# Later parts of VectorE's per-batch work placed behind the fill copies in an attention and expert kernel

**Trace summary.** How to read it: one execution, slowest core, us unless ns; L and a number is a source line. 1 busy time by engine, 2 the same in 40 slices (tenths; PEclk the granted TensorE clock), 3 DMA queues, 4 the chain that set the end, 5 groups by cost and what they waited for, 6 DMA issues and landing times.

```text
span 1343.0 us, 58622 instructions
## 1 busy us (share of the span) xinstructions
PE 1218.9 (91%) x24462; PEld 1068.6 (80%) x24463; DVE 884.0 (66%) x2518; ACT 705.0 (52%) x1707; POOL 321.5 (24%) x461
## 2 busy tenths in 40 slices
PE   6899999999999999999999999988779999999990
PEld 5688788878887887888788788777668999999880
DVE  6888768768877787777777778657463334334335
ACT  5666466555646655655666476445334444444440
POOL 4000111111111111111111112222442445444440
PEclk9999999999999999999999999988898999999995
DMA  6000000000000000000000000011136777777669
GB/s 226 2 4 8 11 12 13 11 11 13 14 11 12 13 14 10 14 13 11 11 13 12 10 14 15 17 42 41 58 85 214 239 247 252 250 249 235 233 217 378
DMA packets 59943, 109.40 MB, mean 81 GB/s; under 512 B 9072, under 2 KB 30192, under 8 KB 59728
## 3 DMA queue, kind: packets, MB, share of 16 engines
q1 hardware_dynamic: 49216, 82.80, 18.1%
q0 software_dynamic: 9216, 19.19, 4.3%
q10 hardware_dynamic: 1296, 4.19, 0.8%
HBM read 28.94 MB, written 24.58 MB: 40 GB/s over the span
## 4 chain that ended last, share of the span: by engine, by line
PE 71%; DVE 15%; issue 5%; DMA 4%; ACT 2%; another core or an unknown queue 1%; SPq 1%; POOL 0%; ACTq 0%; DVEq 0%; POOLq 0%
PE bank L1233 9%; PE bank L1235 8%; PE bank L1407 8%; PE bank L1234 7%; PE bank L1520 7%; PE bank L1333 6%; PE bank L1385 5%; PE bank L1370 5%; PE bank L1359 4%; PE bank L1272 3%; PE bank L1319 3%; DVE qs L843 2%; DVE ks L843 2%; DVE A L898 2%; PE bank L1396 2%
## 5 line engine op out<-in xcount | busy, mean ns | idle before, releaser
L1202 DVE TENSOR_TENSOR aT<-bank,aT 128x256 f32<-128x256 f32 (+1 forms) x216 | 85.7, 419 | 181.0 <-ACT aT L764 175.9
L498 POOL COPY xn<-meta 128x2 f32<-128x2 f32 x128 | 24.2, 189 | 703.1 <-PE bank L1370 432.9
L599 POOL DMA_INDIRECT expert_rows<-yt,wdi x144 | 139.1, 966 | 171.9 <-ACT yt L770 142.3
L1233 PE MATMUL bank<-xTh,Wh 128*128 128x256 f32 x512 | 152.4, 298 | 0.6 <-DVE xs L837 0.6
L637 ACT ACTIVATE kn<-bank 128x512 f32<-128x512 f32 x128 | 69.5, 595 | 154.2 <-PE bank L1319 154.1
L655 ACT ACTIVATE qs<-qs,cvec 128x128 f32<-128x128 f32 x480 | 146.0, 394 | 0.2 <-DVE cvec L890 0.2
L1234 PE MATMUL bank<-xTh,Wl 128*128 128x256 f32 x512 | 145.6, 284 | 0.0
L1235 PE MATMUL bank<-xTl,Wh 128*128 128x256 f32 x512 | 145.6, 284 | 0.0
L1233 PE MATMUL bank<-xtTh,cw 128*128 128x256 f32 (+1 forms) x432 | 135.1, 313 | 5.6 <-DVE xtTl L948 3.5
L502 POOL DMA_INDIRECT sorted_tokens<-xn,slot x128 | 124.2, 971 | 53.6 <-POOL xn L498 49.8
L1407 PEld LDWEIGHTS bank<-WoT,numT 128*128 128x128 f32 x1024 | 124.1, 196 | 15.8 <-issue 13.6
(11 more groups left out here) (216 smaller groups left out, 2815.1 us busy)
## 6 DMA issues: line engine op xcount, KB each, us to landing
cw<-guh SPq DMA_DIRECT2D x73, 352.0 KB
cw<-gul SPq DMA_DIRECT2D x73, 352.0 KB
xt<-sorted_tokens SPq DMA_DIRECT2D x73, 132.0 KB
er<-expert_rows SPq DMA_DIRECT2D x15, 512.0 KB, 8.1
xa<-in_x SPq DMA_DIRECT2D x8, 512.0 KB, 11.3
out<-xa ACTq DMA_DIRECT2D x7, 512.0 KB, 8.4
gu<-in_gate_up_w SPq DMA_DIRECT2D x8, 352.0 KB, 3.2
expert_rows<-yt,wdi POOLq DMA_INDIRECT x144
```

Source lines behind the costliest of these rows:

```text
L599: pool.indirect_dma_start(ys_d, bass.IndirectOffsetOnAxis(ap=wdi[:, q:q + 1], axis=0), yt[:, q, :], None).then_inc(f_sc[q], 16)
L1202: last = dve.tensor_tensor(a_, bank[1 + FT * s + t][0:k, W:2 * W], a_, ALU.mult)
L1233: pe.matmul(dst, ah, bh, start=start, stop=False)
```

**Starting point.**

| | us |
|---|---|
| median of 3 runs | 1263.11 (1262.0 to 1263.94) |
| span of the profiled execution | 1343.0 |
| of it: start and batch 0's preparation | 0 to 63 |
| eight batches through the attention | 63 to 1006 |
| loop over expert tiles | 1006 to 1310 |
| final sum | 1310 to 1343 |
| busy in the span: PE, DVE, ACT, POOL | 1218.9, 884.0, 705.0, 321.5 |

**Reference program.**

```
xn   = layernorm(x)
q,k,v = heads(xn @ Wq.T), heads(xn @ Wk.T), heads(xn @ Wv.T)
q,k  = q / max_n |q_n|,  k / max_n |k_n|            # per batch and head
num  = cumsum(v) + q . cumsum(k v^T);   den = 1..n + q . cumsum(k)
att  = (num / den) @ Wo.T + bo
idx, w = top2(softmax(xn @ router_w)),  w / sum(w)
ffn  = sum over the 2 experts: w * (silu(xn @ gate) * (xn @ up)) @ down
out  = x + att + ffn
```

**Patch.**

`values_parts` and `place_rows` are each cut in two. What frees a bank stays where it was (the sums' first part, the rank's sum); the rest, `values_rest` and `place_rest`, goes behind the four copies of the same chunk. So do `add_bias`, `chunk_stats`, `batch_stats`, `values_before` and `batch_scale`. In c6 `batch_scale` comes ahead of `values_rest`. In the last batch's c0 the choice of experts goes behind the two masks. No instruction is added or removed, and the lists of the other engines stay as they are.

```diff
@@ values_parts
                 part = VC[:, b % 2, :, 0:DH]
-                yf, sf = yv[:].rearrange("p h e -> p (h e)"), pbank("VC", b)[:]
                 link(dve.tensor_copy(part, src))
...
                 dve.sem_inc(e_vcf, 1)
+
+            def values_rest(b):
+                part = VC[:, b % 2, :, 0:DH]
                 link(dve.tensor_copy(part, yv[:]))
                 link(dve.scalar_tensor_tensor(yv[:], part, negf[:, 1:2], yv[:], ALU.mult, ALU.add))
                 dve.tensor_copy(part, yv[:]).then_inc(e_vc, 1)
@@ place_rows
                 dve.tensor_tensor(run[:], src[:, E:2 * E], run[:], ALU.add).then_inc(e_rk, 1)
+
+            def place_rest(b):
+                cs = slice(b * CB, (b + 1) * CB)
                 link(dve.tensor_tensor(incl[:], incl[:], t8[:].unsqueeze(2).broadcast_to([P, E, CB]), ALU.add))
@@ the loop over chunks
                     x_lo(G + 1)
-                    values_before(b + 1)
                 if c > 0:
                     attended(g - 1)
                 if g + 1 < C:
                     state(g + 1)
                 if c == 6 and more:
                     values_parts(b + 1)
-                if c == 0 and not more:
-                    choose_first(b)
-                    choose_second()
                 if c == 0:
                     mask(g + 1)
                 if c < CB - 2:
                     mask(g + 2)
+                if c == 0 and not more:
+                    choose_first(b)
+                    choose_second()
                 if c == rank_at(b):
                     place_rows(b)
+                if more:
+                    if c > 0:
+                        norm_max(G - 1 + c % 2, 1 - c % 2)
+                    for f in range(4):
+                        copy_fill(G, 4 * (c % 2) + f)
+                    if c % 2 == 0:
+                        logits_out(G)
+                if c == 5 and more:
+                    values_before(b + 1)
+                if b < B - 2 and c == 6:
+                    batch_scale(b + 2)
+                if c == 6 and more:
+                    values_rest(b + 1)
+                if c == rank_at(b):
+                    place_rest(b)
                 if c == 0:
                     add_bias(b)
...
-                if b < B - 2 and c == 6:
-                    batch_scale(b + 2)
                 if more:
-                    if c > 0:
-                        norm_max(G - 1 + c % 2, 1 - c % 2)
-                    for f in range(4):
-                        copy_fill(G, 4 * (c % 2) + f)
-                    if c % 2 == 0:
-                        logits_out(G)
                     if c == 1:
```

More of the change, by code:

```diff
@@ L989, in place_rows @@
                 dve.wait_ge(a_r, b + 1)
-                cs = slice(b * CB, (b + 1) * CB)
                 src = pbank("R", b)
@@ L1093, in _ @@
                     values_parts(0)
+                    values_rest(0)
                 norm_max(j, 0)
```

**Predicted.** TensorE was taken as the bound, waiting at L1351 for VectorE. Terms 2.8 + 7.7 + 2.4 + 2.7 = 15.6 us, scaled 14.7, gave 1248.4; 1246.8 unscaled with c3's upper bound. Forecast 1247.5 us, range 1239 to 1258.

**After the run.** Faster: a run takes 0.84% less time than it did.

The changed kernel takes 1252.66 us (median of 4 runs, 1248.76 to 1253.93); the kernel before took 1262.55 beside it (4 runs, 1261.12 to 1263.94). The ratio is 0.9916, with a 95% interval of [0.9893, 0.9938], that is 10.6 us less (7.8 to 13.5). Forecast were 1247.5 us and a gain of 15.6; the time lies in the range, and the gain is two thirds of the forecast.

The account below looks back on a forecast made before the run.

Parts of the forecast that it names:

- What bounds the kernel: TensorE is the bound; work on VectorE wins only TensorE's waits at L1351, the first matmul of each `heads_from` half.
- c0: Bias and statistics behind the copies end one TensorE wait: 0.5 us in five batches, 0.25 in the first, 2.8 in all.
- c3: The rank's later part behind the copies ends both TensorE waits ahead of c4: 1.1 us a batch, 7.7 in all.
- seven batches at 1.1: In c3, both waits (0.5 + 0.6 us) were counted as won in each of seven batches, 7.7 us.
- the other moves: zero: Scan of sums in c5, statistics in c1, c2 and their second part in c4 move where L1351 has no wait: zero.
- c6: Value sums and scales behind the copies; VectorE becomes the path, so 0.4 us in six batches, 2.4 in all.
- The last batch: Masks ahead of the choice of experts let TensorE go on some 2 us sooner: 2.7 us, bounds 0 and 3.5.
- The scale of 0.94: The whole sum, in the long profile's microseconds, was scaled once by 1263/1343 = 0.94: 15.6 us became 14.7.
- Smaller: Rival C: moved work ahead of `heads` delays the outer products, giving back TensorE's win: 6.0 us scaled, 1257; chance 0.16.
- slower: Rival E: copies paced by fills, moved work delays `heads` in c3 and c6: 8 us lost, 1270; chance 0.05.
- Larger: Rival B: all waits go, c6 too, and the last batch gains by full clock: 22 us scaled, 1241; chance 0.12.
- No change: Rival D: an ordinary run may lack the short waits, or a missing buffer takes their place: 1263; chance 0.10.

Follow-up runs that it names:

- single runs: Each part moved alone, against the kernel before: rank 1257.75 us; bias, statistics and scan of sums 1258.01; c6's sums and scales 1261.56; last batch's choice 1264.14.
- kernel with the sums in c7: Changed kernel, with the value sums' later part moved from c6 to c7, between state and mask: 1248.16 us, against 1251.24 for the changed kernel.
- second profile: From a rerun of the unchanged kernel with no edit: 1263.89 us, ratio 1.0006; this profile spans 1262.2 us.
- last run: On top of the value sums' later part in c7, the last batch's bias moved from its c0 to its c5: 1248.56 us, ratio 0.9876.

**Why the prediction was right, and where it was too large.**

**What bounds the kernel: right.** The waits of L1351 went, and TensorE is faster in c0, c3 and c6, the three chunks that end in them, by 11.0 to 11.2 us, which is what the clock shows. That this is near the sum of the waits, 12.1, is in part chance: a wait of 0.42 us costs 0.6 between the starts, so more than 12.1 was freed, and 3.9 came back as the wait for the squares. The Trainium skill's rule of too few buffers ("Perfetto Trace Analysis", Optimization Strategy), which stood against the change, does not hold here: the changed kernel has the same eight banks, and the gap that repeated is gone.

**c0: right.** In the first batch 0.33 us went, and 0.38 to 0.58 in those of batches 1 to 5 that have no "issue" wait there, for 0.25 and 0.5. The sum of 2.6 to 2.7 against 2.8 says less, as it scatters by about 1 us: moved alone, c0 gave 1.4 and 1.7 by the distances and 2.3 by the clock. The 0.71 us of VectorE's idle ahead of `heads` takes up the moved work: in one batch of the changed kernel 0.19 is left.

**c3: the mechanism right, the size too large**, 5.7 us against 7.7. VectorE in c3 of one batch, changed kernel (start us, us, instruction):

```profile
566.14 0.17 DVE L994 TENSOR_TENSOR run<-bank,run 128x8 f32<-128x8 f32 x1
566.22 0.68 DVE L854 TENSOR_REDUCE mx<-bank 128x2 f32<-128x512 f32 x1
566.82 2.81 DVE L843 COPY qs<-bank 128x512 f32<-128x512 f32 x4
569.54 0.21 DVE L998 TENSOR_TENSOR incl<-incl,t 128x64 f32<-128x64 f32 x1
...
572.17 0.48 DVE L810 BATCH_NORM_STATS2 bns<-xa 128x6 f32<-128x128 f32 x2
572.57 0.24 DVE L908 RECIPROCAL rden<-bank 128x4 f32<-128x4 f32 x2
...
574.81 0.88 DVE L917 TENSOR_TENSOR num<-bank,rden 64x256 f32<-64x256 f32 x2
```

The maximum follows the rank's sum directly, and `heads` of c4 follows the moved work without idle time, as forecast. TensorE at the same place, first the unchanged kernel, then the changed one:

```profile
577.79 0.71 PE L1396 MATMUL bank<-ident,num 64*128 64x64 f32 x16
578.98 0.30 PE L1351 MATMUL bank<-VC,sel 64*64 64x260 bf16 x4 [0.48 <-issue]
...
580.17 0.30 PE L1351 MATMUL bank<-VC,sel 64*64 64x260 bf16 x4 [0.42 <-DVE qs L843]
...
585.41 1.17 PE L1385 MATMUL bank<-vaug,kn 64*64 64x65 f32 x64
```

```profile
568.83 0.71 PE L1407 MATMUL bank<-ident,num 64*128 64x64 f32 x16
569.47 0.30 PE L1362 MATMUL bank<-VC,sel 64*64 64x260 bf16 x4
...
570.07 0.28 PE L1362 MATMUL bank<-VC,sel 64*64 64x260 bf16 x4
...
575.48 1.17 PE L1396 MATMUL bank<-vaug,kn 64*64 64x65 f32 x64
```

The halves start 0.60 apart instead of 1.19. From the transposes to the outer products it is 6.65 us instead of 7.62, so 0.97 of the 1.1 was won in this batch. The outer products wait for nothing, but not by the forecast's margin: `heads` ends at 575.69, 0.21 after they have started. The forecast had them wait for all of `heads`; in the code `outer` waits for one bank after the other. The term that was mis-sized is "seven batches at 1.1". Only five of the seven have the first wait: batch 1 has none, and in batch 6, which makes no statistics, its gap is 0.10 us. By batch the gain was 1.13, 0.41, 0.95, 0.98, 0.95, 0.73, 0.58. The forecast took one batch for all; that one batch in seven lacks the first wait stood in its own rows, 12 "issue" waits, six of them c6's.

In the same place "the other moves: zero" hid a part: c3's statistics alone end the first wait. They have no gain of their own beside the rank's, since either is enough to free that bank: by the distances c3 gives 5.6 us with the rank alone, 2.2 with the statistics alone and 5.7 with both, so some 2 us count twice. The times of the single runs exceed the whole in the same way (6.1, 5.3, 2.9 and -0.5, together 13.8, against 10.6 and 12.0), though by no more than their intervals allow.

**c6: right**, 0.46 us in each of six batches for 0.4. VectorE and TensorE from c6 to c7, changed kernel:

```profile
499.20 0.43 DVE L876 CAST VC<-yv 128x512 bf16<-128x512 f32 x1
499.55 0.24 DVE L908 RECIPROCAL rden<-bank 128x4 f32<-128x4 f32 x2
```

```profile
497.01 0.30 PE L1362 MATMUL bank<-VC,sel 64*64 64x260 bf16 x4
...
497.61 0.28 PE L1362 MATMUL bank<-VC,sel 64*64 64x260 bf16 x4
...
505.99 1.06 PE L1283 MATMUL bank<-sq,nsel 128*32 128x512 f32 x8 [1.25 <-ACT sq L631]
```

The halves are 0.60 apart, so both waits are gone. But `heads` now follows the last cast without the 0.71 us of idle, and the squares, which need the query copies behind `heads`, are waited for 1.25 us instead of 0.60. The kernel with the sums in c7 shows the other side: with 1.6 us of VectorE's work out of that stretch, the gain is 1.09.

**The last batch: wrong**, no gain by the clock, 1.8 us at most, against 2.7. The first step held: with the masks ahead, TensorE's wait of 1.61 us for them (2.03 in the earlier trace rows) goes. The failed step is the one behind it, that TensorE's lead takes away idle time of VectorE "at 922.92". VectorE in the last batch, the unchanged kernel's second profile:

```profile
881.16 0.25 DVE L906 RECIPROCAL rden<-bank 128x4 f32<-128x4 f32 x2
...
884.32 0.29 DVE L937 TENSOR_TENSOR xa<-bank,xa 128x128 f32<-128x128 f32 x1
```

The instruction at 884.32 (that of 922.92 in the earlier trace rows) follows `heads` without idle time. The 2.30 us of idle belonged to the first profile, in which TensorE had half its clock there, 0.51; the second profile shows the full clock, 1.00, in that batch until 934. So the term was read from a stretch at half clock that the second execution doesn't have. In the changed kernel TensorE, let go by the masks, waits further on, for an L1381 matmul with no cause shown and then for `num`:

```profile
866.15 0.58 PE L1381 MATMUL bank<-vaug,A 64*64 64x65 f32 x24 [1.27 <-issue]
...
870.95 0.70 PE L1396 MATMUL bank<-vaug,kn 64*64 64x65 f32 x32 [0.22 <-DVE num L913]
```

That wait of 1.27 us stands in for the one that went: at the same matmul of TensorE's list it is there, 1.00 to 1.55 us, in all five profiles of kernels with the masks first, and in none of the seven others. What makes it isn't known (last section).

VectorE has the same rows in both orders from the state in c0 to the second `heads` behind it; first the unchanged kernel, then the changed one:

```profile
871.81 1.43 DVE L933 TENSOR_TENSOR st<-bank,st 128x260 f32<-128x260 f32 x4
...
890.98 0.24 DVE L906 RECIPROCAL rden<-bank 128x4 f32<-128x4 f32 x2
```

```profile
858.63 1.43 DVE L935 TENSOR_TENSOR st<-bank,st 128x260 f32<-128x260 f32 x4
...
877.74 0.24 DVE L908 RECIPROCAL rden<-bank 128x4 f32<-128x4 f32 x2
```

That is 19.17 and 19.11 us, 0.63 and 0.77 of them idle: no 2.7 us were there to win. With the bias out of the stretch as well (the last run), 1.2 us less work, it takes 18.66 against 19.13, and VectorE idles 1.35 for TensorE. So VectorE is the path there by half a microsecond, and TensorE, with the wait that isn't explained, is close behind.

**The scale of 0.94: wrong, though small.** The waits of L1351 are as long in the ordinary execution, 12.1 us, as in the long one, 12.8. What made that one long lies elsewhere (below). Unscaled, the forecast's three terms in c0, c3 and c6 are 12.9 us, against 11.0 measured.

**The rivals.** *Smaller* (6 us) and *slower* rest on the outer products waiting for `num`; they wait once, 0.2 us. *Larger* asked for both of c6's waits, 1.1 us a batch. The change doesn't give that, but the kernel with the sums in c7 does: the room was there, one move further on. (In its sum, 5.5 us for the last batch is not "3.5 and as much again", which is 7.0; with that it comes to some 1240.) *No change* fell with the first result. The chances, 0.57 for 11 to 19 us and 0.16 for less, meet a result at the border of the two. That the time lies in the range is owed in part to its width: two of the four terms were too large, by 2.0 and 2.7 us, and the range reached down to a gain of 5.

**What to carry to other kernels.**

When a bank is waited for, ask in which order the engine that frees it works: everything that no one awaits soon can go behind the copy, and it costs nothing as long as that engine idles ahead of its next awaited work. Count a wait in every repetition before multiplying it. Where the profiled execution is longer than the timed runs, take no term from idle time that a lower clock may have made, and look for another stretch in which the same work ran at full clock.

**What the runs showed of the hardware that was not expected.**

One execution of an unchanged kernel can be 6% longer than the others without more work. Expert loop of the unchanged kernel (window, its length, then busy us of PE, PEld, DVE, ACT, POOL, granted clock, DMA share, GB/s), first the profile ahead of the prediction, then the second:

```profile
1006.00:1310.00 304.00, 290.47 (x2348) 278.27 (x2344) 113.78 (x365) 136.19 (x437) 136.53 (x142) 0.98 0.70 237
```

```profile
949.00:1231.00 282.00, 273.77 (x2350) 272.64 (x2350) 124.38 (x366) 151.55 (x438) 137.99 (x143) 0.99 0.75 258
```

Here 22 of the 80 us went, at nearly the same clock. In the attention, TensorE's waits without a shown cause at the scores (L1333) differ most, again the first profile and then the second:

```profile
PE bank L1333 <- issue: 19.7, 51, 0.8
```

```profile
PE bank L1333 <- issue: 3.1, 5, 0.9
```

By the distances 36 us of the rest are in batches 0 to 6, typically 0.85 in each of c0, c1, c2 and c4, chunks in which these waits stand; 18 are in the last batch, where the granted clock was 0.87 (910.8 to 1005.8) against 0.98 (874.5 to 951.5). What causes the waits isn't known from these runs.

The other "issue" waits look scattered, and are not. If TensorE's matmuls are counted from the program's first, one stands after 2722, 3725, 11499, 12379, 15138 and 20154 of them in all twelve profiles, 0.3 to 1.8 us long. The distances, 1003, 7774, 880, 2759 and 5016 matmuls, are whole multiples of 125.4 to within 3. The wait of 1.27 us in the last batch comes 126 after the last of them. TensorE's list is the same in all kernels here, so this points to something that is tied to its place in the list, and not to data or banks; which, no run tests. In the attention these waits come to 18.8 us before and as much in the changed kernel, more than the change has won. Their lengths differ from profile to profile, which limits what one profile can say of a chunk to about 1 us; this is why distances over all batches were used above.
